# Key selection on the later half of the rows, on half as many index columns, with the bars moved between partitions by transfers

## Chip, cores, metric

One Trainium2 chip, one of its cores. The metric is the device time of one launch in microseconds, the median of several runs. The trace is one execution, profiled. The engines are named as the profile names them: PE (matrix products; PEld its weight loads), DVE (vector), ACT (scalar functions), POOL and SP (here SP only issues transfers).

## What is computed

Six residual blocks on x of 64 batches, 64 rows, 256 features. The change is in the fifth, a self-attention that keeps only some keys for each row and head. It is cut here to that:

```python
q_I = (x @ W_Iq).reshape(Bx, Tx, IH, DI)             # IH = 4 index heads, DI = 32
k_I = (x @ W_Ik).reshape(Bx, Tx, IH, DI)
w = jax.nn.sigmoid(x @ W_Iw)
match_gate = jax.nn.sigmoid(einsum('bthd,bshd->bhts', q_I, k_I) + gate_bias)
imp = repeat(w^T[..., None] * match_gate, H // IH, axis=1) * sigmoid(head_bias)   # H = 16
var_t = jnp.var(where(causal, imp, 0), axis=-1)
k_t = clip(floor(K_BASE * var_t / avg_V), K_MIN, K_MAX)      # 128, 32, 256
sel_scores = where(causal, imp, -inf); sel_scores = where(s < SINK, inf, sel_scores)
keep the k_t largest keys of each row and head
scores = where(sel & causal, q @ k^T / sqrt(HD), -1e30)
out = (softmax(scores) @ v) * sigmoid(x @ W_go);  return out @ W_o
```

At least 32 keys are kept, so a row with at most 32 causal keys keeps them all: of a batch's 64 rows the first 32 select nothing.

## The kernel before

Three phases follow each other; the last one (functions `round_c` of the four engines) holds the fourth to sixth block and goes through 32 rounds of two batches, 128 rows on the 128 partitions. It is software-pipelined by hand: one call of `round_c(r, cross, own, ahead)` does the "own" part of round r (selection, masked attention, output) and the "cross" part of round r+1 (context attention, then the "head": projections and index gates for the next call's own part). The first call has the cross part alone, the last the own part alone; 31 calls have both. Each engine has its own instruction stream in the order written, and waits on semaphores.

For the own part the index gates of 128 rows stand as `match` (4 heads x 64 keys per partition); `imp`, `dev`, `z` and `barred` have 16 x 64 columns per partition (16 heads). `own_keep` makes the number of keys to keep and `z`. `own_drop(n)` runs four times a round; each finds the eight lowest values of each of 16 heads (MAX8 on negated values), spares those that must stay, and overwrites the others (MATCH_REPLACE8, which the trace shows with a MATCH_VALUE_LOAD before each). Before each of the first three drops' successors DVE does `biased(t)` of the cross part: it adds the position bias to the score bank of head group t (`scores(t)` on PE) and takes the maximum, which ACT's exponentials wait for. After `biased(3)` come the last drop, `own_barred` (bars from `z`, added to the scores `e3`, then maximum and subtraction), and `cross_result`, which scales the context output `o2` for PE's `rows`. `carry` is a one-column copy ahead of each loop of drops.

On PE `head_index` and `head_match` make the index logits, `own_projection` comes after them, and `head_gates` makes the output gate and, as four more columns, the logits of `w`. On ACT `head_match` takes the exponential of `match_w` and the Square of `dev`; `head_scores` stands behind it and moves the two transposes of `qk_pad`. SP issues per round the loads of context and x for round r+2 and the store of round r.

Of the kernel before, what the change touches and what calls it, by code (L numbers as in the profile page):

```python
# [10 lines left out]
P = 128  # L11
# [55 lines left out]
def perceiver_kernel(nc, x, ctx, L0x, L0a, ffn, L1x, L1a, L1f, consts, out):  # L67
# [10 lines left out]
    with stack:  # L78
# [38 lines left out]
        gate_bias = sb("gate_bias", [IH])  # L117
        head_gate = sb("head_gate", [J, T])
# [3 lines left out]
        causal = sb("causal", [SQ])  # L122
        excluded = sb("excluded", [SQ])
# [103 lines left out]
        out_gate = C("out_gate", [D + IH])  # L227
        v_gate = C("v_gate", [BPR, D])
        v3 = C("v3", [BPR, D])
        match_w = C("match_w", [IH * SQ + IH])  # L230
        match = match_w[:, 0:IH * SQ].rearrange("p (h s) -> p h s", h=IH)
        weight = match_w[:, IH * SQ:]
        carrier = C("carrier", [1])
        imp = C("imp", [J, T, SQ])
        dev = C("dev", [J, T, SQ])
        mean3 = C("mean3", [J, T])
        keep_n = C("keep_n", [J, T])
        no_drop = C("no_drop", [H, DROPS])
        z = C("z", [H, SQ])
        low8 = C("low8", [H, 8])  # L240
# [67 lines left out]
        s3_moved = act_event(sem("s3_moved"), 1)  # L308
        barred_added = dve_event(sem("barred_added"), 1)
# [6 lines left out]
        c_step = dve_event(sem("c_step"), 25)  # L316
# [3 lines left out]
        match_ps = banks[:, 0:J, SK:SK + SQ]  # L320
# [142 lines left out]
        def _(sp):  # L463
# [52 lines left out]
            for j in range(J):  # L516
                load(head_gate[:, j, :], L1a["head_bias"].rearrange("(t j) -> j t", j=J)[j].partition_broadcast(P),
                     c_small_loaded, allow_slow_non_contiguous=True)
# [110 lines left out]

            def store_c(r):  # L630
# [13 lines left out]
            store_c(ROUNDS - 2)  # L644
            store_c(ROUNDS - 1)
# [62 lines left out]
        def _(pe):  # L708
# [235 lines left out]
            pe.wait_ge(c_small_loaded, 16 * (3 + J))  # L944
# [116 lines left out]
            def round_c(r, cross, own, ahead):  # L1061
# [145 lines left out]
                def head_match():  # L1207
# [1012 lines left out]
```

## Time and profile before

| what | us |
|---|---|
| median of 3 runs | 5467.11 |
| lowest, highest run | 5458.37, 5470.1 |
| span of the profiled execution (first to last instruction) | 5464.3 |
| last phase, from some 3040 us on | 2424 |

The run time of the profiled execution is not listed apart from its span. In the rows below, times are in microseconds from the span's start; "busy" of an engine counts its instructions, not its waits; PEclk is the granted clock of PE as a share of full speed.

### The profile page before, as it was taken

What the parts mean: (1) busy time and instruction counts of PE and PEld (TensorE: products, weight loads), DVE (VectorE), ACT (ScalarE), POOL (GpSimd) and SP (SyncE); (2) the same over time, 40 slices, a digit from 0 to 9 for tenths busy, and PEclk for the clock granted to TensorE, in tenths of its full rate; (3) what the DMA queues carried; (4) which work ended last, traced back from release to release, by engine and by line L of the source; (5) the groups of instructions that cost most, each with busy time, mean ns of one, the idle gap of its engine ahead of it and who ended that gap; (6) DMA issues with size and microseconds to landing.
All of it is one profiled execution on the core that took longest, in us unless ns stands there. A gap on an engine that the chain in (4) does not pass through costs nothing.

```text
span 5464.3 us, 100920 instructions
## 1 busy us (share of the span) xinstructions
PE 4468.2 (82%) x36706; PEld 2928.8 (54%) x36706; DVE 3106.6 (57%) x11013; ACT 1663.8 (30%) x4196; POOL 128.0 (2%) x234
## 2 busy tenths in 40 slices
PE   4899999999999999999577777777777777777775
PEld 2555555555555555555355555555555555555553
DVE  1333334333333333334345488888888888888887
ACT  1222232222222222222122233333333333333332
POOL 0000000000000000000000000000000000000000
PEclk9899999999999999999799877777777777777776
DMA  3100000000000000000210100000000000000000
GB/s 79 23 12 12 7 11 12 12 7 11 12 12 7 11 12 12 7 11 4 73 40 29 32 6 12 12 12 12 12 12 6 12 12 12 12 12 12 6 12 4
DMA packets 107394, 83.74 MB, mean 15 GB/s; under 512 B 33568, under 2 KB 106576, under 8 KB 106832
## 3 DMA queue, kind: packets, MB, share of 16 engines
q1 hardware_dynamic: 107344, 83.07, 5.4%
q8 instruction: 31, 0.51, 0.0%
q14 instruction: 19, 0.16, 0.0%
HBM read 70.44 MB, written 12.60 MB: 15 GB/s over the span
## 4 chain that ended last, share of the span: by engine, by line
issue 92%; PE 3%; POOL 2%; DVE 1%; SPq 1%; ACT 1%; DMA 0%; POOLq 0%; ACTq 0%; DVEq 0%
PE banks L1098 1%; SPq L468 1%; PE banks L750 1%; POOL rstd L663 0%; DMA avg_inv<-in_L_attn_variance_ema 0%; POOL c_rstd L690 0%; POOL rstd L667 0%; POOL rstd L686 0%; PE banks L981 0%; PE banks L1024 0%; PE banks L1050 0%; POOL b_rstd L679 0%; PE banks L1090 0%; DVE z L2057 0%; DVE low L2051 0%
## 5 line engine op out<-in xcount | busy, mean ns | idle before, releaser
L750 PE MATMUL banks<-cT,wkv 128*128 128x512 f32 x1024 | 511.1, 622 | 5.6 <-ACT kT L1365 4.8
L750 PE MATMUL banks<-wkv,cT 128*128 128x512 f32 x1024 | 479.8, 601 | 9.8 <-ACT oT L1365 7.8
L1384 ACT ACTIVATE probs<-banks,neg_max 128x256 f32<-128x256 f32 x512 | 238.3, 470 | 610.4 <-DVE neg_max L1704 610.3
L2057 DVE MATCH_REPLACE8 z<-low,z 128x64 f32<-128x64 f32 x2048 | 399.3, 209 | 0.0
L1711 DVE COPY probsT<-banks 128x512 f32<-128x512 f32 x256 | 177.1, 692 | 382.6 <-PE banks L816 382.6
L1704 DVE TENSOR_REDUCE neg_max<-banks 128x2 f32<-128x512 f32 x256 | 177.1, 692 | 297.3 <-PE banks L806 297.3
L806 PE MATMUL banks<-kT,qT 64*64 64x256 f32 (+1 forms) x2048 | 329.1, 409 | 0.8 <-DVE cT L1681 0.8
L1365 ACT ACTIVATE v<-banks 128x512 f32<-128x512 f32 x192 | 114.7, 597 | 700.0 <-PE banks L750 536.2
L750 PEld LDWEIGHTS banks<-cT,wkv 128*128 128x128 f32 x1024 | 174.4, 190 | 231.9 <-issue 219.4
L1098 PE MATMUL banks<-ccT,wk 128*128 128x512 f32 x512 | 264.7, 653 | 25.4 <-ACT ccT L1500 25.0
L750 PEld LDWEIGHTS banks<-wkv,cT 128*128 128x128 f32 x1024 | 182.0, 190 | 177.8 <-issue 154.5
L2051 DVE MAX8 low<-z 128x8 f32<-128x64 f32 x2048 | 270.7, 210 | 0.0
L1521 ACT ACTIVATE probs<-probs,neg_max 128x256 f32<-128x256 f32 x512 | 252.7, 499 | 49.7 <-DVE neg_max L1964 49.7
L1090 PE MATMUL banks<-ident,probs 128*128 128x128 f32 x1024 | 154.7, 299 | 122.4 <-ACT probs L1521 122.4
L1177 PEld LDWEIGHTS banks<-v,probs2T 128*64 128x64 f32 x4096 | 180.4, 181 | 66.8 <-issue 61.8
L1090 PEld LDWEIGHTS banks<-ident,probs 128*128 128x128 f32 x1024 | 121.7, 151 | 158.0 <-issue 144.8
L806 PEld LDWEIGHTS banks<-kT,qT 64*64 64x64 f32 (+1 forms) x2048 | 127.2, 145 | 137.3 <-issue 125.5
L816 PEld LDWEIGHTS banks<-ident,probs 128*128 128x128 f32 x1024 | 125.1, 141 | 128.5 <-issue 126.6
L1090 PE MATMUL banks<-ident,qk_pad 128*128 128x128 f32 x256 | 54.6, 352 | 169.5 <-ACT qk3T L1500 169.5
L828 PE MATMUL banks<-v,probsT 128*64 128x64 f32 x4096 | 187.6, 231 | 3.9
L1177 PE MATMUL banks<-v,probs2T 128*64 128x16 f32 x4096 | 190.1, 240 | 0.0
L750 PE MATMUL banks<-xnT,wq 128*128 128x128 f32 x1024 | 181.5, 359 | 0.6 <-ACT xnT L1365 0.6
(272 smaller groups left out, 8116.0 us busy)
## 6 DMA issues: line engine op xcount, KB each, us to landing
c_in<-in_ctx SPq DMA_DIRECT2D x32, 512.0 KB, 3.7
cc_in<-in_ctx SPq DMA_DIRECT2D x32, 512.0 KB, 3.7
x_in<-in_x SPq DMA_DIRECT2D x32, 128.0 KB, 2.0
x_after_a<-x_out SPq DMA_DIRECT2D x32, 128.0 KB, 1.7
f<-in_L_ffn_f SPq DMA_DIRECT2D x1, 4096.0 KB, 12.8
f<-in_L_ffn_f SPq DMA_DIRECT2D x2, 2048.0 KB, 22.6
xb_in<-x_after_a SPq DMA_DIRECT2D x32, 128.0 KB, 2.0
xnbT<-x_after_a SPq DMA_DIRECT2D x32, 128.0 KB, 2.1
```

The source lines that it names most:

```text
L750: last = pe.matmul(bank[:, cols], lhs(h), rhs(h), start=h == 0, stop=h == DH - 1)
L806: last = pe.matmul(s_ps[toks, i % 2, hh, :], qT[rows, i, toks], kT[rows, i, b * SK:(b + 1) * SK], start=True, stop=True)
L828: last = pe.matmul(o_ps[b * SQ:(b + 1) * SQ, cols], probsT[:, i % 2, hh, kk, b * SQ:(b + 1) * SQ], v[:, b * KT + kk, cols], start=kk == 0, ...
L1090: last = pe.transpose(bank[:, t * P:(t + 1) * P], src[:, (base + t) * P:(base + t + 1) * P], ident[:, :])
L1098: last = pe.matmul(bank[:, cols], lhs(h), rhs(h), start=h == 0, stop=h == DH - 1)
L1177: last = pe.matmul(o2_ps[b * SQ:(b + 1) * SQ, cols], probs2T[:, t % 2, j, kk, b * SQ:(b + 1) * SQ], v2[:, b * KT + kk, cols], start=kk == ...
L1384: last = act.activation(probs[:, i % 2, hh, :], s_ps[:, i % 2, hh, :], ACT.Exp, bias=neg_max[:, n:n + 1], accum_out=row_sum[:, n:n + 1])
L1521: last = act.activation(probs2[:, t % 2, j, :], probs2[:, t % 2, j, :], ACT.Exp, bias=neg_max2[:, t, j:j + 1], accum_out=row_sum2[:, t, j: ...
L1704: dve.tensor_reduce(neg_max[:, 2 * i:2 * i + 2], s_ps[:, i % 2], AX, ALU.max, negate=True).then_inc(max_ready.sem, 1)
L1711: dve.tensor_copy(probsT[:, i % 2].rearrange("p a b c -> p (a b c)"), pT_ps)\
L2051: last = dve.max(low8[:, h, :], z[:, h, :])
L2057: last = dve.match_replace(z[:, h, :], low8[:, h, :], z[:, h, :], DROPPED)
```

## The change

The first 32 rows of each batch get a fixed causal bar, written once before the phase (`early_causal` into `barred`). The later 32 rows of both batches make 64 rows; they are laid out twice, so that partitions 0 to 63 hold index heads 0 and 1 and partitions 64 to 127 index heads 2 and 3 (`SIDES` = 2, `IG` = 2). `match`, `imp`, `dev`, `z`, `no_drop` and `low8` get half as many columns, and each drop works on 8 heads per partition. The weight logits come from PE into this layout by eight small products in `head_match`, and go from PSUM to DVE directly. The bars of the later rows are made in `late_bar` in the split layout; SP moves them into `barred` with four transfers per round (one for each side and batch), and DVE waits for these (`bars_moved`) in `own_masked` ahead of the add. The last drop and the bars stand ahead of `biased(2)`; the add, maximum and subtraction stay behind `biased(3)`.

```diff
+SIDES = 2
+IG = IH // SIDES
+HK = H // SIDES
+LATE = SQ - K_MIN
...
-        out_gate = C("out_gate", [D + IH])
+        out_gate = C("out_gate", [D])
-        imp = C("imp", [J, T, SQ])
+        imp = C("imp", [J, IG, SQ])
-        z = C("z", [H, SQ])
+        z = C("z", [HK, SQ])
+        late_bar = C("late_bar", [J, IG, SQ])
...
+        weight_ps = banks[:, IG, SK:SK + IG]
...
+            def move_bars(r):
+
+                sp.wait_ge(late_barred.sem, late_barred.at(r, 1))
+                for k in range(SIDES):
+                    for b in range(BPR):
+                        sp.dma_start(barred[b * SQ + K_MIN:(b + 1) * SQ, :, k * IG:(k + 1) * IG, :],
+                                     late_bar[k * SQ + b * LATE:k * SQ + (b + 1) * LATE, :, :, :]).then_inc(bars_moved.sem, 16)
...
                 load_c_context(r + 2)
                 load_c_x(r + 2)
+                move_bars(r)
                 store_c(r)
...
                     for b in range(BPR):
-                        for j in range(J):
-                            rows = slice(HS * j, HS * (j + 1))
-                            toks = slice(b * SQ, (b + 1) * SQ)
-                            last = pe.matmul(match_ps[toks, j, :], index_qk[rows, 0, toks], index_qk[rows, 1, toks],
+                        toks, late = slice(b * SQ, (b + 1) * SQ), slice(b * SQ + K_MIN, (b + 1) * SQ)
+                        for k in range(SIDES):
+                            to = slice(k * SQ + b * LATE, k * SQ + (b + 1) * LATE)
+                            for h in range(DH):
+                                pe.matmul(weight_ps[to, :], cxnT[:, h, late], w_iw[:, h, k * IG:(k + 1) * IG],
+                                          start=h == 0, stop=h == DH - 1)
+                        for i in range(IH):
+                            rows = slice(HS * i, HS * (i + 1))
+                            k, g = i // IG, i % IG
+                            to = slice(k * SQ + b * LATE, k * SQ + (b + 1) * LATE)
+                            last = pe.matmul(match_ps[to, g, :], index_qk[rows, 0, late], index_qk[rows, 1, toks],
                                              start=True, stop=True)
...
-                    fill("head_left", products([(lambda h: cxnT[:, h, :], lambda h: wgo3[:, h, :], slice(0, D)),
-                                                (lambda h: cxnT[:, h, :], lambda h: w_iw[:, h, :], slice(D, D + IH))]))
+                    fill("head_left", product(lambda h: cxnT[:, h, :], lambda h: wgo3[:, h, :], slice(0, D)))
...
-                    act.activation(out_gate[:, D:], left[:, D:D + IH], ACT.Copy)
...
+            dve.tensor_copy(barred[:, :, :, :].rearrange("p j t s -> p (j t) s"), bc(z[:, 0, :], 1, H)).then_inc(c_setup, 1)
...
                     dve.wait_ge(match_made.sem, match_made.at(r + 1, 1))
+                    dve.tensor_scalar(weight, weight_ps, LEAST, None, ALU.max)
                     dve.tensor_tensor(match, match_ps, bc(gate_bias[:, :], 2, SQ), ALU.add).then_inc(match_read.sem, 1)
...
                     carry()
-                    for h in range(H):
+                    for h in range(HK):
                         last = dve.max(low8[:, h, :], z[:, h, :])
...
                 def own_barred():
-                    then(dve.tensor_scalar(flat(barred), z[:, :, ::-1], BARRED_BELOW, -1e30, ALU.is_le, ALU.mult))
-
+                    dve.tensor_scalar(flat(late_bar), z[:, :, ::-1], BARRED_BELOW, -1e30, ALU.is_le, ALU.mult)\
+                       .then_inc(late_barred.sem, 1)
+                    dve.wait_ge(late_barred.sem, late_barred.at(r, 1))
+
+                def own_masked():
+
+                    dve.wait_ge(bars_moved.sem, bars_moved.at(r, 16 * SIDES * BPR))
                     dve.wait_ge(s3_moved.sem, s3_moved.at(r, 1))
...
                     if own and t < T - 1:
                         own_drop(t)
+                        if t == T - 2:
+                            own_drop(T - 1)
+                            own_barred()
                     if cross:
                         biased(t)
                 if own:
-                    own_drop(T - 1)
-                if own:
-                    own_barred()
+                    own_masked()
```

How the program's order changes is seen at three places of a round with both parts; rows that only set registers are left out.

DVE, before, from the third drop's replacements to the scaling of `o2` (`probs` rows are `biased`, `low` and `z` rows a drop):

```order
L2057 MATCH_REPLACE z<-low,z 128x64 x16
L1962 TENSOR_TENSOR probs<-banks,rel 128x1024
L1964 TENSOR_REDUCE neg_max<-probs 128x4
L2051 MAX low<-z 128x8 x16
L2054 TENSOR_TENSOR low<-low,no_drop 128x128
L2061 TENSOR_SCALAR barred<-z 128x1024
L2064 TENSOR_TENSOR e<-e,barred 128x1024
L2066 TENSOR_REDUCE m<-e 128x16
L2067 TENSOR_TENSOR e<-e,m 128x1024
L1970 TENSOR_TENSOR o<-banks,row_sum 128x256
```

The two `probs` rows stand twice there (`biased(2)` and `biased(3)`), and the last drop and the bars come after both. The same place of DVE in the changed program:

```order
L2087 MATCH_REPLACE z<-low,z 128x64 x8
L2081 MAX low<-z 128x8 x8
L2084 TENSOR_TENSOR low<-low,no_drop 128x64
L2091 TENSOR_SCALAR late_bar<-z 128x512
L1992 TENSOR_TENSOR probs<-banks,rel 128x1024
L1994 TENSOR_REDUCE neg_max<-probs 128x4
L2099 TENSOR_TENSOR e<-e,barred 128x1024
L2101 TENSOR_REDUCE m<-e 128x16
L2102 TENSOR_TENSOR e<-e,m 128x1024
L2000 TENSOR_TENSOR o<-banks,row_sum 128x256
```

The third drop's replacements are followed at once by the last drop (its own replacements are the first row again) and the bars; both `biased` come after these.

PE, before, from the query and key projections of the head to the value gates (`w_iw` is the weight product, `wo` the own projection):

```order
L1098 MATMUL banks<-w_qk,cxnT 128x512 x2
L1098 MATMUL banks<-cxnT,w_index 128x128 x4
L1216 MATMUL banks<-index_qk 64x64 x8
L1098 MATMUL banks<-wo,o3T 128x256 x2
L1098 MATMUL banks<-wgo,cxnT 128x256 x2
L1098 MATMUL banks<-w_iw,cxnT 128x4 x2
L1230 MATMUL banks<-wgv,cxnT 64x256 x8
```

PE, the same place after:

```order
L1120 MATMUL banks<-w_qk,cxnT 128x512 x2
L1120 MATMUL banks<-cxnT,w_index 128x128 x4
L1239 MATMUL banks<-w_iw,cxnT 32x2 x4
L1245 MATMUL banks<-index_qk 32x64 x4
L1239 MATMUL banks<-w_iw,cxnT 32x2 x4
L1245 MATMUL banks<-index_qk 32x64 x4
L1120 MATMUL banks<-wo,o3T 128x256 x2
L1120 MATMUL banks<-wgo,cxnT 128x256 x2
L1258 MATMUL banks<-wgv,cxnT 64x256 x8
```

The weight products moved from behind `wgo` to ahead of the index match, and from two of 128 rows to eight of 32.

SP, the body of the loop over rounds after the change:

```order
L635 DMA cc_in<-in_ctx 128x4x256
L640 ISA [waits c_x_copied]
L640 DMA cx_in<-x_after_b 128x256
L647 DMA barred<-late_bar 32x4x128 [waits late_barred]
L647 DMA barred<-late_bar 32x4x128 x3
L652 ISA [waits c_out_ready]
L652 DMA out<-cx_out 128x256
```

The four `barred` rows are new; the rest is as before.

## Rows read from the trace of the kernel before

**Rows 1.** Busy time by engine (sum, count), PEclk, DMA share, GB/s: last phase.
```profile
3040.00:5464.00 2424.00, 1818.43 (x16513) 1255.73 (x16512) 1939.09 (x8654) 851.28 (x2176) 53.70 (x97) 0.77 0.04 11
```

**Rows 2.** One line of the kernel: count, duration in ns (min/median/max), first and last start.
```profile
L2044 DVE SCALAR_TENSOR_TENSOR z<-imp,excluded x32: 1224/1226/1226, 3138.7 to 5414.2; 128x1024 f32<-128x1024 f32 x32
```

**Rows 3.** Timeline: start, duration, engine, line, operation, count, idle time before and releaser.
```profile
4008.55 0.42 ACT L1541 ACTIVATE match_w<-match_w 128x260 f32<-128x260 f32 x1
...
4016.05 1.06 ACT L1543 ACTIVATE dev<-dev 128x1024 f32<-128x1024 f32 x1 [7.08 <-DVE dev L2023]
...
4017.02 0.58 ACT L1500 ACTIVATE qk3T<-banks 128x512 f32<-128x512 f32 x1
...
4017.65 1.09 PE L1090 MATMUL banks<-ident,qk_pad 128*128 128x128 f32 x4 [5.23 <-ACT qk3T L1500]
```

**Rows 4.** Timeline of ACT, PE and DVE, middle of the same round.
```profile
4047.66 0.51 ACT L1521 ACTIVATE probs<-probs,neg_max 128x256 f32<-128x256 f32 x1 [0.67 <-DVE neg_max L1964]
...
4053.88 1.09 PE L1090 MATMUL banks<-ident,probs 128*128 128x128 f32 x8 [2.76 <-ACT probs L1521]
4054.90 3.38 PE L1177 MATMUL banks<-v,probs2T 128*64 128x16 f32 x64
...
4060.42 0.42 DVE L1970 TENSOR_TENSOR o<-banks,row_sum 128x256 f32<-128x256 f32 x1
...
4060.90 0.69 PE L1090 MATMUL banks<-ident,o 128*128 128x128 f32 x2 [2.62 <-DVE o L1970]
```

**Rows 5.** Timeline of DVE: the first drop of the round and `biased(0)`.
```profile
4022.36 2.12 DVE L2051 MAX8 low<-z 128x8 f32<-128x64 f32 x16
...
4024.91 0.08 DVE L2057 MATCH_VALUE_LOAD z<-low,z 128x8 f32 x1
...
4028.42 1.23 DVE L1962 TENSOR_TENSOR probs<-banks,rel 128x1024 f32<-128x1024 f32 x1 [0.32 <-PE banks L1156]
```

**Rows 6.** Groups of instructions: busy us in all, mean ns, idle before.
```profile
L2017 DVE RECIPROCAL match_w<-match_w 128x260 f32<-128x260 f32 x32 | 56.9, 1778 | 1.1
...
L2020 DVE TENSOR_TENSOR imp<-match_w,head_gate 128x1024 f32<-128x1024 f32 x32 | 39.2, 1225 | 1.1
...
L2040 DVE TENSOR_TENSOR no_drop<-keep_n,drop_below 128x512 f32<-128x512 f32 x32 | 22.1, 692 | 1.1
...
L2018 DVE TENSOR_TENSOR match_w<-match_w 128x256 f32<-128x256 f32 x32 | 13.6, 425 | 1.1
```

**Rows 7.** Timeline of PE: products with few moving columns.
```profile
4003.86 0.50 PE L1098 MATMUL banks<-w_iw,cxnT 128*128 128x4 f32 x4
...
4044.15 1.13 PE L1177 MATMUL banks<-v,probs2T 128*64 128x16 f32 x32
```

**Rows 8.** Timeline of SP: the loads for round r+2.
```profile
4019.15 0.38 SPq L623 DMA_DIRECT2D cc_in<-in_ctx  x1
4019.72 0.35 SPq L628 DMA_DIRECT2D cx_in<-x_after_b  x1
```

**Rows 9.** Transfers by tile: count, KB of each, median us from issue to landing.
```profile
cx_in<-x_after_b SPq DMA_DIRECT2D x32, 128.0 KB, 3.5
out<-cx_out SPq DMA_DIRECT2D x32, 128.0 KB, 1.7
...
w_qk<-in_L_attn_W_q SPq DMA_DIRECT2D x1, 256.0 KB, 4.2
```

**Rows 10.** Timeline of PE, the last call.
```profile
5444.47 1.11 PE L1090 MATMUL banks<-ident,e 128*128 128x128 f32 x4 [30.20 <-ACT e L1563]
```

**Rows 11.** Slices of 2 us of the round, columns as in rows 1.
```profile
4018.00:4020.00 2.00, 1.31 (x42) 0.91 (x42) 1.84 (x5) 0.60 (x1) 0.00 (x0) 0.50 0.19 66
...
4054.00:4056.00 2.00, 2.00 (x34) 1.83 (x35) 1.97 (x18) 1.08 (x2) 0.00 (x0) 0.82 0.00 0
```

**Rows 12.** Timeline of PE: one shape at two places of the round.
```profile
4022.62 3.78 PE L1098 MATMUL banks<-xn2T,wq 128*128 128x128 f32 x16 [0.94 <-ACT xn2T L1500]
...
4072.88 1.05 PE L1098 MATMUL banks<-cxnT,w_index 128*128 128x128 f32 x8
```

More of the change, by code:

```diff
@@ L226, in perceiver_kernel @@
         qk3T = C("qk3T", [2, T, P])
-        out_gate = C("out_gate", [D + IH])
+        out_gate = C("out_gate", [D])
         v_gate = C("v_gate", [BPR, D])
         v3 = C("v3", [BPR, D])
-        match_w = C("match_w", [IH * SQ + IH])
-        match = match_w[:, 0:IH * SQ].rearrange("p (h s) -> p h s", h=IH)
-        weight = match_w[:, IH * SQ:]
+        match_w = C("match_w", [IG * SQ + IG])
+        match = match_w[:, 0:IG * SQ].rearrange("p (g s) -> p g s", g=IG)
+        weight = match_w[:, IG * SQ:]
         carrier = C("carrier", [1])
-        imp = C("imp", [J, T, SQ])
[L235 to L238, printed above, removed]
-        z = C("z", [H, SQ])
-        low8 = C("low8", [H, 8])
+        imp = C("imp", [J, IG, SQ])
+        dev = C("dev", [J, IG, SQ])
+        mean3 = C("mean3", [J, IG])
+        keep_n = C("keep_n", [J, IG])
+        no_drop = C("no_drop", [HK, DROPS])
+        z = C("z", [HK, SQ])
+        low8 = C("low8", [HK, 8])
+        late_bar = C("late_bar", [J, IG, SQ])
         barred = C("barred", [J, T, SQ])
@@ L642, in _ @@
                 load_c_x(r + 2)
+                move_bars(r)
                 store_c(r)
-            store_c(ROUNDS - 2)
-            store_c(ROUNDS - 1)
+            for n in (ROUNDS - 2, ROUNDS - 1):
+                move_bars(n)
+                store_c(n)
             sp.wait_ge(c_x_stored.sem, c_x_stored.at(ROUNDS, 0))
@@ L1535, in head_gates @@
                     act.wait_ge(o3_ready.sem, o3_ready.at(r + 1, 0))
-                    act.activation(out_gate[:, D:], left[:, D:D + IH], ACT.Copy)
-                    act.activation(out_gate[:, 0:D], left[:, 0:D], ACT.Tanh, scale=0.5).then_inc(head_left_moved.sem, 1)
+                    act.activation(out_gate[:, :], left[:, 0:D], ACT.Tanh, scale=0.5).then_inc(head_left_moved.sem, 1)
                 def head_match():
@@ L2018, in head_index @@
                     then(dve.tensor_tensor(match, match, bc(weight, 2, SQ), ALU.mult), "cross")
-                    then(dve.tensor_tensor(match, match, bc(causal[:, :], 1, IH), ALU.mult), "cross")
+                    then(dve.tensor_tensor(match, match, bc(causal[:, :], 1, IG), ALU.mult), "cross")
                     then(dve.tensor_tensor(imp[:, :, :, :], bc(match, 1, J), bc(head_gate[:, :, :], 3, SQ), ALU.mult), "cross")
@@ L2039, in own_keep @@
                     then(dve.tensor_scalar(keep_n[:, :, :], keep_n[:, :, :], float(K_MIN), None, ALU.max))
-                    then(dve.tensor_tensor(no_drop[:, :, :], bc(flat2(keep_n), 2, DROPS), bc(drop_below[:, :], 1, H), ALU.is_ge))
+                    then(dve.tensor_tensor(no_drop[:, :, :], bc(flat2(keep_n), 2, DROPS), bc(drop_below[:, :], 1, HK), ALU.is_ge))
                     then(dve.tensor_scalar(no_drop[:, :, :], no_drop[:, :, :], -100.0, None, ALU.mult))
-                    then(dve.scalar_tensor_tensor(z[:, :, :], flat(imp)[:, :, ::-1], TINY, bc(excluded[:, :], 1, H), ALU.max,
+                    then(dve.scalar_tensor_tensor(z[:, :, :], flat(imp)[:, :, ::-1], TINY, bc(excluded[:, :], 1, HK), ALU.max,
                                                   ALU.subtract, reverse1=True))
@@ L2055, in own_drop @@
                     carry()
-                    for h in range(H):
+                    for h in range(HK):
                         last = dve.match_replace(z[:, h, :], low8[:, h, :], z[:, h, :], DROPPED)
@@ L2184, in shape_constants @@
     rows = np.arange(P)
-    query, keys = (rows % SQ)[:, None], np.arange(SQ)[None]
+    keys = np.arange(SQ)[None]
+    query = (K_MIN + rows % LATE)[:, None]
     return {
```

34 lines of the change are left out of this document (21 added, 13 removed).

## Prediction

> **What bounds the kernel now.** The stages first [rows 1]: in the last phase VectorE (DVE) is busy 1939 of 2424 us (80%), TensorE (PE) 1818 (75%) at a mean granted clock of 0.77, so neither is a wall by itself. The change touches this phase alone. One line that runs once a round gives the round: 32 runs from 3138.7 to 5414.2 us are 31 steps of 73.4 us [rows 2]. In that time the three engines hand work round in a ring (index logits, sigmoid, gates, scores, exponentials, outputs, projection, next index logits), so a DVE instruction is worth its time only where PE or ScalarE (ACT) waits for it. I looked for those places in the timeline of the round from 4000 us. There are three:
> - after the index gates, PE waits 5.23 us for the second transpose of qk_pad; ACT moves the first one late, because it stands behind the Square, which waits for dev [rows 3];
> - ACT waits 0.67 us for the third score maximum, since DVE was in a drop [rows 4];
> - PE waits 2.62 us for o at 4060.90, because DVE still has the last drop, the bars and three passes over e3 ahead of it [rows 4].
> Elsewhere in that stretch PE and ACT wait for each other (2.76 us for the exponentials before the transposes at 4053.88 [rows 4]), and a DVE that comes early gains nothing there.
>
> **What the change takes from DVE.** One drop now runs from its first MAX8 at 4022.36 to 4028.10, where DVE begins to wait (4028.42 less 0.32): 5.75 us, of which 16 MAX8 take 2.12 and, from 4024.91, the 16 pairs of load and replace 3.19 [rows 5]. With 8 of each they take half, and the small add and the copies stay: about 3.05, so 2.7 less, four times, 10.8 us. A pass over 128x1024 takes 1.225 and one over 128x512 0.692 [rows 6]: 0.53 less for each of imp, mean, dev (1.6), keep_n, z (1.07). The reciprocal of 260 columns takes 1.778 [rows 6]; for 130 I take half, 0.89 less (not under 0.6 less if a third of it is fixed). no_drop goes from 512 to 256 columns, from 0.692 to 0.425 [rows 6]; the bars and no_drop's factor, which shrink alike, are taken at the same 0.27 and half of it: 0.67 less. Two passes over match and two small ones are put at 0.35, a third of what two such passes of 0.425 take. In all 15.3 us of DVE a round. This is not the gain; the gain is what the three waits give back.
>
> **First wait.** On its way lie the reciprocal (0.89), two match passes and the +1 (0.35), imp, mean and dev (1.6): 2.8 us. ACT's exponential shrinks from 0.42 to about 0.28, its Square from 1.06 to 0.60 (as a 128x512 move takes, 0.58) [rows 3]: 0.6. Together 3.4 us earlier, all inside PE's wait, which falls from 5.23 to 1.8. The scores, the x transposes, the queries and scores(0) behind it are PE and ACT work, so the whole 3.4 arrives. DVE stays ahead of it: the keep steps (1.5 less) and one drop (2.7 less) on top of 2.8 bring it to biased(0) before PE's scores(0), for which it waited 0.32 already [rows 5].
>
> **Second and third.** Two drops stand before biased(2) now. Counted in old times, biased(0) frees DVE near 4030.9 (4028.42 and two passes of 1.22). Before, one drop, biased(1) and another drop follow: 5.75 + 2.5 + 5.75 = 14.0. After, three drops, biased(1) and the bars: 9.2 + 2.5 + 0.45 = 12.1. So biased(2) comes 1.9 earlier, and ACT's 0.67 goes. After biased(3), near 4048, only the add, the maximum and the subtraction on e3 are left, 3.7 us, over by 4052; out3 ends at 4058.28 (4054.90 and 3.38) [rows 4]. DVE then scales o at once: its 0.42 and two hand-overs leave PE about 0.5 of the 2.62, so 2.1 less.
>
> **What it adds.** Eight weight products (16 PE records, 32 stationary columns, 2 moving) stand before the index match, in front of wo, for which DVE waits. No row has this shape. Sixteen-column products over 64 stationary columns go at 1.13/32 = 0.035 us each, the old weight product over 128 columns at 0.50/4 = 0.125 [rows 7]. So 0.57 to 2.0 us; I take 0.57, the nearer shape. Against it stand the old product behind wgo (0.50) and ACT's small copy (some 0.1), on the same path: net nothing; at the upper bound +1.4 a round.
>
> The four transfers a round stand on SP's queue behind the loads of round r+2, which SP issues early in the round [rows 8], and ahead of this round's store, which nobody waits for until the next round's end. The trace has no transfer from SBUF to SBUF. Two issues follow each other by 0.57 us [rows 8]; a 128 KB store lands 1.7 us after its issue, cx_in, right behind a 512 KB load, 3.5 [rows 9]. With four issues that is 4.0 to 5.8 us from the bars' end; if each waited for the one before, 4 x 1.7 + 0.6 = 7.4. I take 4.6. What hides it: biased(2) and biased(3), 4.9 us, and then, until ACT is free for the exponential of e3 (behind the move of the last transposes, near 4055), another 4: 8.9 in all. Behind the waiting add on DVE stand the reciprocal and the scaling of o, due near 4057.6, 2.6 us later still. So both ends cost nothing. A page of the Trainium skill ("SBUF — State Buffer", "Can I just issue two DMAs to hit both halves?") says that two transfers in flight serialise instead of adding up; by that 7.4 would be nearer than 4.6, and the sum the same.
>
> **Sum.** 3.4 + 0.67 + 2.1 + 0 = 6.2 us a round, 31 rounds: 192 us. The first call has only the index chain: 3.4. In the last there is no cover: PE waits 30.20 us for e3 [rows 10]; there keep, drops and bars give 12.6 and the exposed transfers take 4.6 back: 8. Start-up: four more issues of 0.4 against half the elements to load, put at nothing. 5464.3 - 203 = 5261 us of span; the median of the runs shown (5467.1) lies 2.8 above the span, so **5264 us**.
>
> **The clock.** PE's clock falls to 0.50 (1.2 GHz) twice in this round: it is there in the slice from 4018, after the 5.23 us wait, and falls in the slice from 4054, after the 2.76 us wait [rows 11]. The sum keeps both. The second stays, since nothing in the wait before it changes. The first is open. What lies in it: the queries, 16 records in 3.78 us, where 8 of the same shape take 1.05 after 4072.88, mostly at full clock (1.7 saved) [rows 12], and, put at the same share, scores(0), the first half of the values and the qk_pad and x transposes: 2.0 more, 3.7 us a round.
>
> **Rivals.**
> - *The first dip vanishes* with its wait (1.8 us for 5.23): 9.9 a round, 307 + 11 less: **5149 us**. For it: the wait loses two thirds. Against: before the queries PE has only transposes and small products, and the other dip came after no more than 2.76 us, with transposes round it. I give 0.20. The skill ("TensorE: Matmul & The Clock Gate", "HAM oscillation") states that a PE that waits between bursts starts each burst at half clock, and that closing the gap keeps it warm; it speaks for this rival; the trace agrees in that each dip stands behind a long wait, and cannot say whether 1.8 us is short enough.
> - *All DVE time counts*: 15.3 x 31 + 11, less than now: **4982 us**. Against it, the ring: PE and ACT hold it elsewhere. 0.05.
> - *The transfers come late* (slower). If each of the four takes 4.2, as the 256 KB weight load does [rows 9], one after the other, the bars land 16.8 after their making, 7.9 beyond the cover: DVE's add, o, and the projection wait, and a round costs 7.9 - 6.2 = 1.7 more, 53 in 31; the last call loses 12.2 more than the 11 of the ends: about **5521 us**. It decides from 15.1 us on; below that the change still gains. 0.04.
> - *Half the gain*: the dips move onto denser work (w_idx, wgv) or weight products cost 2.0: 3 to 4.8 a round, **5310 to 5365 us**. 0.11.
>
> **Numbers.** Forecast 0.60 (5225 to 5310: the weight products' bounds, half a dip either way). For 8 in 10 the range takes in the first rival and the upper part of the last: 5140 to 5325. Slower by over 0.2% (11 us, about what these runs tell from no change): 0.04; the same: 0.01; faster: 0.95.
>
> **What would show it.** Right: round step near 67 us, PE's wait before the second qk_pad transposes near 2 us, before o near 0.5, no DVE wait at the add of the bars, DVE now waiting for scores, o2 and wo. Wrong: DVE idle before that add; the match later than 1.5 us after index_qk is moved; a clock with one dip a round, or three.

## The result and the profile after

The changed kernel takes 5283.2 us (median of 4 runs, 5279.3 to 5288.5) against 5465.2 for the kernel before on the same chip (5458.4 to 5470.1): ratio 0.9669, 95% interval 0.9657 to 0.9681. Forecast were 5264 us, 5140 to 5325 and faster, so sign, range and size (203 us forecast, 182 measured) hold. What is left to explain is 5.3 us a round for 6.2, and a start that came out shorter.

Kernel after, the last phase as in [rows 1], and the line that runs once a round as in [rows 2]:

```profile
3040.00:5277.00 2237.00, 1801.90 (x16848) 1239.17 (x16846) 1453.22 (x5578) 824.47 (x2144) 53.50 (x97) 0.78 0.06 16
```

```profile
L2074 DVE SCALAR_TENSOR_TENSOR z<-imp,excluded x32: 691/693/694, 3123.8 to 5235.1; 128x512 f32<-128x512 f32 x32
```

DVE loses a quarter of its busy time (1939 to 1453 us; 15.1 us a round over the 31 steps, 15.3 forecast) and the round goes from 73.4 to 2111.3 / 31 = 68.1 us. The span is 5277.5 in place of 5464.3: of the 186.8 less, 164.2 lie in the 31 steps, 7.7 behind the last z (50.1 to 42.4), 14.9 ahead of the first (3138.7 to 3123.8).

Kernel after, timeline of the round from 4005 us, the places of [rows 3], [rows 4] and [rows 5]:

```profile
4006.08 0.63 ACT L1570 ACTIVATE dev<-dev 128x512 f32<-128x512 f32 x1 [4.32 <-DVE dev L2053]
4006.62 0.58 ACT L1528 ACTIVATE qk3T<-banks 128x512 f32<-128x512 f32 x1
4007.25 0.66 PE L1112 MATMUL banks<-ident,qk_pad 128*128 128x128 f32 x4 [1.94 <-ACT qk3T L1528]
...
4017.22 1.23 DVE L1992 TENSOR_TENSOR probs<-banks,rel 128x1024 f32<-128x1024 f32 x1 [3.19 <-PE banks L1178]
...
4035.94 0.51 ACT L1549 ACTIVATE probs<-probs,neg_max 128x256 f32<-128x256 f32 x1
...
4038.58 1.21 DVE L2099 TENSOR_TENSOR e<-e,barred 128x1024 f32<-128x1024 f32 x1
...
4042.94 1.09 PE L1112 MATMUL banks<-ident,probs 128*128 128x128 f32 x8 [2.76 <-ACT probs L1549]
...
4047.21 0.42 DVE L2000 TENSOR_TENSOR o<-banks,row_sum 128x256 f32<-128x256 f32 x1 [4.11 <-PE banks L1199]
...
4047.69 0.69 PE L1112 MATMUL banks<-ident,o 128*128 128x128 f32 x2 [0.59 <-DVE o L2000]
```

All three waits are where the prediction put them: 1.94 before the second qk_pad transposes (1.8 forecast), none before the third exponentials, 0.59 before o (0.5). The add of the bars at 4038.58 has no wait. DVE now waits for PE, 3.19 for scores(0) and 4.11 for the outputs. The clock falls twice in this round, as it did in the round read before the change: it is 0.50 from 4012 to 4020 and from 4046 to 4060.

Kernel after, timeline of PE at the index match, timeline of SP, and that transfer's row (count, KB, median us to landing), as in [rows 7] and [rows 9]:

```profile
4062.38 0.30 PE L1239 MATMUL banks<-w_iw,cxnT 128*32 128x2 f32 x8 [0.47 <-ACT index_qk L1528]
4062.61 0.31 PE L1245 MATMUL banks<-index_qk 32*32 32x64 f32 x8
4062.85 0.30 PE L1239 MATMUL banks<-w_iw,cxnT 128*32 128x2 f32 x8
4063.08 0.31 PE L1245 MATMUL banks<-index_qk 32*32 32x64 f32 x8
...
4032.54 2.62 SPq L647 DMA_DIRECT2D barred<-late_bar  x4
...
barred<-late_bar SPq DMA_DIRECT2D x128, 64.0 KB, 2.1
```

The two blocks of weight products take 0.23 us each up to the next start (0.57 forecast for both). The four issues follow each other by 0.65 us (2.62 for all four), and the last one lands 2.1 after its own issue, which makes 4.1 from the bars to their arrival (4.6 forecast). In `halves_only` (below), where nothing covers them, DVE waits 4.2 a round for them. The page of the Trainium skill that the prediction weighed ("SBUF — State Buffer", "Can I just issue two DMAs to hit both halves?") says that transfers in flight serialise. If each of the four had waited for the whole of the one before, four times 2.1 would make 8.4; the trace shows 4.1. Whether their bytes went one after another within this time no run shows.

### The profile page after: what moved, and what is told of

Same layout as the page of the kernel before. It is cut to its first block, busy times and chain, and to the rows that moved or that the text cites. A ratio compares the mean times of both kernels' runs of the same rounds, so it can differ in the third digit from the quotient of the medians.

```text
span 5277.5 us, 98720 instructions
## 1 busy us (share of the span) xinstructions
PE 4457.5 (84%) x37090; PEld 2916.9 (55%) x37090; DVE 2622.7 (50%) x7943; ACT 1636.5 (31%) x4164; POOL 127.5 (2%) x234
## 4 chain that ended last, share of the span: by engine, by line
issue 92%; PE 3%; POOL 2%; SPq 1%; DVE 1%; ACT 1%; DMA 0%; POOLq 0%; ACTq 0%; DVEq 0%
PE banks L1120 1%; SPq L477 1%; PE banks L772 1%; POOL rstd L685 0%; POOL c_rstd L712 0%; POOL rstd L689 0%; PE banks L1003 0%; POOL rstd L708 0%; PE banks L1046 0%; PE banks L1112 0%; PE banks L1072 0%; POOL b_rstd L701 0%; PE banks L1199 0%; ACT probs L1549 0%; DMA avg_inv<-in_L_attn_variance_ema 0%
## 5 line engine op out<-in xcount | busy, mean ns | idle before, releaser
L1120 PE MATMUL banks<-ccT,wk 128*128 128x512 f32 x512 | 245.6, 613 | 28.6 <-ACT ccT L1528 25.1
L1112 PE MATMUL banks<-ident,probs 128*128 128x128 f32 x1024 | 142.8, 283 | 122.6 <-ACT probs L1549 122.6
L1992 DVE TENSOR_TENSOR probs<-banks,rel 128x1024 f32<-128x1024 f32 x128 | 156.7, 1224 | 177.6 <-PE banks L1178 170.7
L2087 DVE MATCH_REPLACE8 z<-low,z 128x64 f32<-128x64 f32 x1024 | 200.6, 209 | 0.0
L1199 PEld LDWEIGHTS banks<-v,probs2T 128*64 128x64 f32 x4096 | 168.2, 170 | 54.2 <-issue 52.6
L1199 PE MATMUL banks<-v,probs2T 128*64 128x16 f32 x4096 | 177.9, 233 | 0.2 <-issue 0.2
L850 PEld LDWEIGHTS banks<-v,probsT 128*64 128x64 f32 x4096 | 152.3, 137 | 45.8 <-issue 37.5
```

The lines of the kernel that those rows point to most:

```text
L850: last = pe.matmul(o_ps[b * SQ:(b + 1) * SQ, cols], probsT[:, i % 2, hh, kk, b * SQ:(b + 1) * SQ], v[:, b * KT + kk, cols], start=kk == 0, ...
L1112: last = pe.transpose(bank[:, t * P:(t + 1) * P], src[:, (base + t) * P:(base + t + 1) * P], ident[:, :])
L1120: last = pe.matmul(bank[:, cols], lhs(h), rhs(h), start=h == 0, stop=h == DH - 1)
L1199: last = pe.matmul(o2_ps[b * SQ:(b + 1) * SQ, cols], probs2T[:, t % 2, j, kk, b * SQ:(b + 1) * SQ], v2[:, b * KT + kk, cols], start=kk == ...
L1992: dve.tensor_tensor(probs2[:, t % 2], s2_ps, rel[:, J * t:J * (t + 1), :], ALU.add).then_inc(s2_read.sem, 1)
L2087: last = dve.match_replace(z[:, h, :], low8[:, h, :], z[:, h, :], DROPPED)
```

## Where 5.3 a round comes from

Groups of PE instructions over the 31 steps (busy us in all, mean ns of one record | idle us before, and what ended it), and the stretch itself. Kernel before:

```profile
L1098 PE MATMUL banks<-ccT,wk 128*128 128x512 f32 x480 | 247.0, 650 | 23.8 <-ACT ccT L1500 23.5
...
L1098 PE MATMUL banks<-wv,ccT 128*128 128x256 f32 x496 | 141.6, 448 | 0.0
...
L1156 PE MATMUL banks<-k2T,q2T 32*64 32x256 f32 x1984 | 94.2, 438 | 56.0 <-DVE probs L1962 30.8 <-ACT q2T L1500 22.9 <-issue 0.7
...
L1090 PE MATMUL banks<-ident,qk_pad 128*128 128x128 f32 x248 | 52.8, 352 | 162.3 <-ACT qk3T L1500 162.3
...
L1098 PE MATMUL banks<-cxnT,w_index 128*128 128x128 f32 x248 | 39.7, 313 | 0.0
...
L1090 PE MATMUL banks<-ident,o 128*128 128x128 f32 x62 | 21.3, 447 | 51.0 <-DVE o L1970 51.0
...
3138.70:5414.20 2275.50, 1738.68 (x15958) 1202.59 (x15942) 1871.81 (x8365) 821.09 (x2102) 50.55 (x92) 0.77 0.03 10
```

Kernel after:

```profile
L1120 PE MATMUL banks<-ccT,wk 128*128 128x512 f32 x480 | 229.2, 610 | 26.9 <-ACT ccT L1528 23.6
...
L1120 PE MATMUL banks<-wv,ccT 128*128 128x256 f32 x496 | 164.1, 502 | 0.0
...
L1120 PE MATMUL banks<-xn2T,wq 128*128 128x128 f32 x496 | 116.9, 430 | 31.2 <-ACT xn2T L1528 31.2
...
L1178 PE MATMUL banks<-k2T,q2T 32*64 32x256 f32 x1984 | 99.5, 461 | 27.5 <-ACT q2T L1528 22.9 <-DVE probs L1992 3.8 <-issue 0.7
...
L1120 PE MATMUL banks<-cxnT,w_index 128*128 128x128 f32 x248 | 52.0, 383 | 0.0
L1112 PE MATMUL banks<-ident,qk_pad 128*128 128x128 f32 x248 | 44.4, 309 | 60.3 <-ACT qk3T L1528 60.3
...
L1112 PE MATMUL banks<-ident,o 128*128 128x128 f32 x62 | 21.3, 446 | 18.2 <-DVE o L2000 18.2
...
3123.80:5235.10 2111.30, 1733.11 (x16341) 1195.24 (x16327) 1403.29 (x5389) 795.07 (x2072) 50.36 (x92) 0.79 0.06 15
```

Divided by 31: the wait at qk_pad falls by 3.29, the scores' wait for DVE by 0.87 (PE waits there for the same late `biased` as ACT does for the third maximum; ACT's wait falls by 1.4), the wait for o by 1.06: 5.2 together. PE's busy time falls by 0.18. So what is missing was lost at o: 1.06 for 2.1. The round that the prediction read had the long wait of [rows 4] and no wait of PE at the scores; the next one has it the other way round:

```profile
4118.94 0.69 PE L1156 MATMUL banks<-k2T,q2T 32*64 32x256 f32 x16 [1.91 <-DVE probs L1962]
...
4134.14 0.69 PE L1090 MATMUL banks<-ident,o 128*128 128x128 f32 x2 [0.60 <-DVE o L1970]
```

Kernel before, the round after the one from 4000 us. From the fourth of its 31 rounds to the thirtieth, 0.6 and 2.6 take turns at o, so the mean is 51.0 / 31 = 1.65, and 2.62 was worth half. In the rounds with 0.6, PE has waited 1.9 for DVE at the scores.

The busy time that stays the same is a balance. The values (448 to 502 ns a record) and w_index (313 to 383) now lie longer at half clock, the key products (650 to 610) and the qk_pad transposes (352 to 309) shorter. The keys show what the one round read could not: before, the clock falls a third time in every second round, behind the wait of 1.91 at the scores (it is 0.53 from 4120 to 4122, and 1.00 at this place one round earlier). After the change it stays up there.

**The start.** First product of PE, kernel before, kernel after, and run `start` (below):

```profile
59.76 1.25 PE L945 MATMUL banks<-rel 32*16 32x320 f32 x2 [59.76 <-DMA avg_inv<-in_L_attn_variance_ema]
```

```profile
50.21 1.24 PE L967 MATMUL banks<-rel 32*16 32x320 f32 x2 [50.21 <-DMA avg_inv<-in_L_attn_variance_ema]
```

```profile
41.80 1.24 PE L964 MATMUL banks<-rel 32*16 32x320 f32 x2 [41.80 <-DMA avg_inv<-in_L_attn_variance_ema]
```

PE starts 9.55 us earlier, with half the single elements of head_gate loaded ahead of avg_inv; that it is these loads which hold PE, `start` shows. The prediction put this at nothing. How much of it reaches the first z is not shown: 9.55 and the 3.4 forecast for the first call would be 12.9 of the 14.9 ahead of it, but in `start` PE begins 8.4 earlier still and the first z comes only 4.9 earlier (3118.9), and in nine runs with the start of the changed kernel it lies between 3122.6 and 3131.8.

## The experiments

For each run the step of a round (from the line of z) and, over the same 31 steps, PE's idle and busy time a round (span less busy, and busy, of the stretch as above, by 31) and its granted clock:

| kernel | median us | ratio to before (95%) | step | PE idle | PE busy | clock |
|---|---|---|---|---|---|---|
| before | 5465.2 | 1 | 73.40 | 17.3 | 56.1 | 0.77 |
| after | 5283.2 | 0.9669 (0.9657, 0.9681) | 68.11 | 12.2 | 55.9 | 0.79 |
| halves_only | 5325.7 | 0.9754 (0.9739, 0.9769) | 69.35 | 14.7 | 54.6 | 0.80 |
| move_only | 5722.7 | 1.0481 (1.0465, 1.0497) | 81.67 | 22.1 | 59.6 | 0.73 |
| chain_long | 5294.3 | 0.9696 (0.9681, 0.9710) | 68.34 | 14.3 | 54.1 | 0.82 |
| wait_long | 5319.9 | 0.9738 (0.9722, 0.9754) | 69.31 | 14.7 | 54.6 | 0.80 |
| square | 5185.3 | 0.9492 (0.9479, 0.9505) | 64.88 | 11.1 | 53.8 | 0.82 |
| bars_late | 5284.9 | 0.9674 (0.9659, 0.9688) | 68.17 | 12.2 | 56.0 | 0.79 |
| bars_later | 5392.0 | 0.9868 (0.9853, 0.9883) | 71.63 | 15.9 | 55.7 | 0.78 |
| drop_out | 5279.1 | 0.9665 (0.9650, 0.9680) | 68.12 | 12.1 | 56.0 | 0.79 |
| start | 5275.3 | 0.9656 (0.9643, 0.9669) | 68.24 | 12.2 | 56.0 | 0.79 |
| fill_one | 5223.7 | 0.9559 (0.9543, 0.9575) | 66.26 | 8.9 | 57.4 | 0.86 |
| best_fill | 5065.6 | 0.9273 (0.9257, 0.9288) | 61.52 | 9.5 | 52.0 | 0.94 |
| best_fit | 4988.5 | 0.9136 (0.9117, 0.9155) | 59.04 | 7.0 | 52.0 | 0.96 |

(Before stands with its median beside after; beside the others it was 5459.4 to 5464.6. In the last three, busy holds products that nobody reads.)

**The two parts apart.** `halves_only` undoes the move in the changed kernel, `move_only` makes it in the kernel before:

```diff
-                        if t == T - 2:
-                            own_drop(T - 1)
-                            own_barred()
                     if cross:
                         biased(t)
                 if own:
+                    own_drop(T - 1)
+                    own_barred()
                     own_masked()
```

> The changed kernel (5283 us, round step 68.1) with the last drop and the bars put back behind biased(3), so that only the halving is left. Theory of the prediction (the halving pays in the index chain, the move pays the second and third wait): biased(3) ends near 4038.6 in the round from 4005 us, then a drop of 3.05, bars 0.45, transfers 4.7 that nothing hides any more, and three passes of 1.22: o is scaled near 4051 in place of 4047.2, so 3.7 more a round, 31 x 3.7 = 115, about 5398 us (5370 to 5430). Rival, the order counts for nothing: 5283 +- 10. Rival, exposed transfers are dearer than 4.7 (one after the other, 7.4 or more): 5480 or more.

> The kernel before (5465 us, round step 73.4) with its last drop, full width, and its bars moved ahead of biased(2), no halving and no transfers. Theory: three full drops and the bars (3 x 5.75 + 0.7) stand before biased(2), which comes 6.4 later than before (0.67 of a wait was there already), while PE's 2.62 us before o goes: about 4.3 more a round, 133 in 31 rounds, near 5600 us (5560 to 5640). So the move pays only with drops of half the length. Rival, the move alone carries the second and third wait: 31 x 2.8 less, 5378 us.

The halving alone gives 4.05 a round, and the move adds 1.24 to it; on its own the move costs 8.3. Groups of PE, as above, for `halves_only`, its add of the bars on DVE, and groups of PE for `move_only`:

```profile
L1120 PE MATMUL banks<-wv,ccT 128*128 128x256 f32 x496 | 146.7, 460 | 0.0
...
L1120 PE MATMUL banks<-cxnT,w_index 128*128 128x128 f32 x248 | 39.0, 310 | 0.0
L1112 PE MATMUL banks<-ident,qk_pad 128*128 128x128 f32 x248 | 38.9, 280 | 60.4 <-ACT qk3T L1528 60.4
...
L1112 PE MATMUL banks<-ident,o 128*128 128x128 f32 x62 | 21.4, 448 | 98.0 <-DVE o L2000 98.0
```

```profile
L2099 DVE TENSOR_TENSOR e<-e,barred 128x1024 f32<-128x1024 f32 x31 | 38.0, 1225 | 130.2 <-DMA barred<-late_bar 130.2
```

```profile
L1156 PE MATMUL banks<-k2T,q2T 32*64 32x256 f32 x1984 | 113.7, 524 | 235.7 <-DVE probs L1962 212.1 <-ACT q2T L1500 22.9 <-issue 0.7
...
L1090 PE MATMUL banks<-ident,o 128*128 128x128 f32 x62 | 21.3, 446 | 18.4 <-DVE o L1970 18.4
```

In `halves_only` o waits 3.16 a round, 2.57 more than after: the wait that I expected, at two thirds of its size. Half of it comes back in busy time, -1.3, of which the values are 0.56 and w_index 0.42. In `move_only` the wait for o goes (1.65 to 0.59) and the scores wait 6.84 for DVE where it was 0.99: 5.8 more, where 6.4 was forecast. The other 3.5 are busy time at a clock of 0.73. So the direction of both was right. Both sizes missed: by what busy time did in the two, and in `halves_only` by a shorter wait as well.

**The first wait made longer.** `chain_long` lengthens the index chain, `wait_long` ACT's work ahead of the first qk3T move alone:

```diff
-                    then(dve.tensor_tensor(imp[:, :, :, :], bc(match, 1, J), ...), "cross")
+                    for _ in range(4):
+                        then(dve.tensor_tensor(imp[:, :, :, :], bc(match, 1, J), ...), "cross")
```

```diff
                     act.activation(dev[:, :, :, :], dev[:, :, :, :], ACT.Square).then_inc(dev_squared.sem, 1)
+                    for n in range(5):
+                        act.activation(spare_row[:, n, :], wo3[:, :, :].rearrange("p a b -> p (a b)"), ACT.Copy)
```

> The changed kernel with the pass that makes imp (128x512, 0.69) done four times in place of once: 3 x 0.72 = 2.17 us more in the index chain between the sigmoid and dev, everything else as it is. Theory (this chain sets PE's wait before the second qk_pad transposes, one for one): 32 x 2.17 = 69 more, 5352 us (5335 to 5365), that wait near 4.1 us. Rival, the ring is held elsewhere once the wait is below 2 us: 5283 +- 10. Rival, a longer wait makes the clock fall earlier, onto lighter work: less than 50 more.

> The changed kernel with five copies of 128x512 on ACT (0.6 us each, into rows that nobody reads) between the Square and the first move of qk3T: PE's wait before the second qk_pad transposes goes from 1.94 to about 5.0 us, as it was before the change, and nothing else is added; DVE is not held. Theory of the prediction (the wait arrives one for one): 3.0 x 32 = 96 more, 5379 us. Rival that the run with the longer chain suggests (a longer wait is followed by a shorter stretch at half clock, which gives most of it back; there 2.17 cost 0.23 a round): 0.3 to 0.6 a round, 5290 to 5303 us, with the value products behind it near 3.7 us in place of 5.5.

The wait itself arrives one for one: it is 4.12 in `chain_long` (127.8 / 31), 2.18 more than after, and idle time grows by 2.05. But the time grows by only 0.2%, because busy time falls by 1.83. Groups of PE, `chain_long`, and the wait in `wait_long`:

```profile
L1120 PE MATMUL banks<-xn2T,wq 128*128 128x128 f32 x496 | 115.5, 427 | 29.4 <-ACT xn2T L1528 29.4
L1120 PE MATMUL banks<-wv,ccT 128*128 128x256 f32 x496 | 115.3, 386 | 0.0
...
L1112 PE MATMUL banks<-ident,qk_pad 128*128 128x128 f32 x248 | 39.0, 280 | 127.8 <-ACT qk3T L1528 127.8
```

```profile
L1113 PE MATMUL banks<-ident,qk_pad 128*128 128x128 f32 x248 | 43.4, 303 | 142.7 <-ACT qk3T L1529 142.7
```

The values take 386 ns a record, 502 after: the half-clock stretch behind the wait is over before them, while the queries (427) lie in it as before. In `wait_long` the wait is 4.60 (5.0 was meant), idle time 2.46 more, busy time 1.26 less, the time 0.7% more. The theory of the chain forecast 69 and 96 us where 11 and 37 came, so it fails as a price of the whole step, though not as a price of the wait. The rival of `chain_long` that gave less than 50 holds; the one of `wait_long`, 7 to 20 us, does not. That the clock falls onto lighter work in `chain_long` is shown (the own scores take 321 ns a record for 271), why its stretch is shorter there is not.

**The first wait made shorter.**

```diff
-                    act.wait_ge(dev_ready.sem, dev_ready.at(r + 1, 1))
-                    act.activation(dev[:, :, :, :], dev[:, :, :, :], ACT.Square).then_inc(dev_squared.sem, 1)
                 def head_scores():
                     move("head_left", qk3T[:, 0], parts=T, scale=HD ** -0.5)
+                    act.wait_ge(dev_ready.sem, dev_ready.at(r + 1, 1))
+                    act.activation(dev[:, :, :, :], dev[:, :, :, :], ACT.Square).then_inc(dev_squared.sem, 1)
```

> The changed kernel with ACT's Square of dev put between the two moves of qk3T in place of ahead of both. Theory (PE's wait of 1.94 us before the second qk_pad transposes is the Square standing in front of the first move): the move can start at 4005.4 in place of 4006.62, the second transposes 1.05 to 1.2 earlier, Square itself starts no later; 1.1 x 31 = 34 less, 5249 us (5243 to 5262), the wait near 0.8. Rival, DVE is late next (keep and the first drop before biased(0), where DVE now has 3.19 us of slack): nothing gained, 5283. Rival, with the wait below 1 us the first clock dip goes as well: 34 + up to 31 x 3.7 less, near 5140.

Groups of PE, `square`:

```profile
L1120 PE MATMUL banks<-wv,ccT 128*128 128x256 f32 x496 | 129.0, 418 | 0.0
L1120 PE MATMUL banks<-xn2T,wq 128*128 128x128 f32 x496 | 109.4, 411 | 32.3 <-ACT xn2T L1528 32.3
...
L1112 PE MATMUL banks<-ident,qk_pad 128*128 128x128 f32 x248 | 38.9, 280 | 21.3 <-ACT qk3T L1528 21.3
```

The wait falls to 0.69 (21.3 / 31), 1.25 less, and 98 us go, between the theory (34) and the rival in which the first dip goes too (near 143): of 3.2 a round 1.1 is idle time, 2.1 is busy time. The dip is not gone; the queries still take 411 ns a record (430 after), but the values are down to 418.

**How late the bars may come.** SP waits for one more event before it sends, `max2_ready` in `bars_late`, `probs2_ready` in `bars_later`:

```diff
                 sp.wait_ge(late_barred.sem, late_barred.at(r, 1))
+                if cross:
+                    sp.wait_ge(max2_ready.sem, max2_ready.at(r + 1, T))
```

> The changed kernel with SP sending the four transfers only after the fourth score maximum of the next batch is made (biased(3) over), 6.1 us later. They land near 4.7 + 6.1 = 10.8 us after the bars in place of 4.7. By the prediction's cover of 8.9 us this costs 1.9 a round, 59 in 31: 5342 us. By the trace of the changed kernel the exponential of e3 may come as late as the end of outputs (o is due at 4047.2, three passes and a reciprocal of 3.95 before it, so bars landed by 4043.2, 10.7 after their making): 0 to 0.2 a round, 5283 to 5290 us. A wait of DVE at the add of bars of about 4.8 us must show in every round either way.

> The same, but sent only after the fourth exponentials (probs(3) ready on ACT, near 4042.8): bars land near 4047.5, 15 us after their making. By the prediction (cover 8.9, break-even with the whole gain of a round at 15.1): 6.1 more a round, 189 in 31, 5472 us, no better than the kernel before. By the cover of 10.7 read from the trace after: 4.3 more, 133, 5416 us. If DVE's add and what is behind it does not hold PE at o: 5283.

Add of the bars on DVE over the 31 steps, `bars_late`, then `bars_later`, and there PE's wait for o:

```profile
L2101 DVE TENSOR_TENSOR e<-e,barred 128x1024 f32<-128x1024 f32 x31 | 38.0, 1225 | 126.5 <-DMA barred<-late_bar 126.5
```

```profile
L2101 DVE TENSOR_TENSOR e<-e,barred 128x1024 f32<-128x1024 f32 x31 | 38.0, 1225 | 255.1 <-DMA barred<-late_bar 255.1
...
L1114 PE MATMUL banks<-ident,o 128*128 128x128 f32 x62 | 21.4, 448 | 129.7 <-DVE o L2002 129.7
```

With 126.5 / 31 = 4.1 us of wait at the add a round `bars_late` takes as long as the changed kernel. With 8.2, `bars_later` loses 3.5 a round, as PE's wait for o grows by 3.6 (4.18 for 0.59). In the changed kernel DVE comes to the add 6.1 after the bars are made, so the bars of these two runs arrive about 10.1 and 14.3 after their making, earlier than the 10.8 and 15 expected, which counted 4.7 for the four transfers. The cover is then 14.3 less 3.5, near 10.8: what the trace after gave (10.7), not the 8.9 of the prediction, which let the cover end at the exponential of e3. Bars that come 14.3 late cost less than the whole gain.

**DVE time that no longer counts, and the start.** `drop_out` leaves out `own_drop(T - 1)`. `start` loads the head biases as one row:

```diff
-                    load(head_gate[k * SQ:(k + 1) * SQ, j, :], L1a["head_bias"].rearrange("(t j) -> j t", j=J)[j, ...])
+            load(head_row[:, :], L1a["head_bias"].partition_broadcast(P), c_small_loaded)
...
+                side = head_row[half, :].rearrange("p (t j) -> p j t", j=J)[:, :, k * IG:(k + 1) * IG]
+                last = dve.tensor_scalar(head_gate[half, :, :], side, LEAST, None, ALU.max)
```

> The changed kernel without its fourth drop (the keys that the last eight positions would take away stay), which takes 3.2 us of DVE out ahead of biased(2). Theory (behind the change DVE is ahead of PE and ACT there, biased(2) waits 0.22 for the bars and biased(3) 0.97 for PE): 0 to 0.2 a round, and 3.2 in the last call, where nothing covers it: 5274 to 5280 us. Rival, every us of DVE still counts: 3.2 x 32 = 102 less, 5181 us.

> The changed kernel with head_gate loaded by one transfer of 16 neighbouring elements per partition into a row of its own, and sorted into place by the clamp on DVE (two instructions for one), in place of eight transfers of single elements. Theory (the start-up waits for these eight loads and for avg_inv behind them, 6.3 us from issue to landing): avg_inv is issued near 39 and lands 2 to 3 later, PE's first product starts near 41.5 in place of 50.2 us, 8.7 less: 5274.5 us (5271 to 5278). Rival, phase A waits next for something else that lands as late: 5283 +- 3.

3.1 us less of DVE a round (1403 to 1307 us in 31) leaves the step at 68.12: at this place DVE time no longer counts, and the rival that every us of it does falls. `start` moves PE's first product to 41.80, 8.4 earlier; its median is 8 lower than that of after, but the intervals overlap, so this is shown in the trace of the start and not in the time.

**The clock by itself.** Products that nobody reads, on PE in front of its waits:

```diff
+                def spare(n):
+                    for _ in range(n):
+                        pe.matmul(proj2_ps, ident[:, :], wo3[:, 0, :], start=True, stop=True)
...
                         fill("head_left", transposes(qk_pad[:, n].rearrange("p t j c -> p (t j c)"), T))
+                        spare(8 if n == 0 else 2)
...
                 def queries():
+                    spare(4)
...
+                    if t == T - 1:
+                        spare(10)
                     pe.wait_ge(probs2_ready.sem, probs2_ready.at(r + 1, t + 1))
```

`fill_one` has the first two places, `best_fill` the third with the edits of `square` and `start`; `best_fit` has these edits too, all three places with 1, 1, 2 and 6 products, and two products ahead of the transposes of cxn.

> The changed kernel with 14 products of 128x256 on PE that nobody reads, in its waits ahead of the first clock dip: 8 (1.9 us at full clock) in the wait of 1.94, 2 in the one of 0.69 before the own scores, 4 in the one of 1.05 before the queries. If the dip comes from these waits, it goes: 1.7 less at the queries, 0.5 at scores(0), 1.6 at the values, 3.7 a round, 115 less, 5168 us. If it stays as it is, the fillers cost nothing at full clock and up to 0.9 a round at half clock: 5283 to 5311 us.

> The changed kernel with the Square between the two moves, the single load of the head biases, and 10 such products (2.3 us) in PE's wait of 2.76 before the transposes of the fourth exponentials. Without the products I expect 5178 (5185 less 8). If the second dip (17 us, from there to w_index) comes from this wait, it goes: 1.6 less at w_qk, 0.75 at w_index, 0.8 at the projection, near 1 at the own outputs and the transposes, 4 to 5 a round, 5025 to 5055 us. If it only starts later, onto the index match and the gates: 5150 to 5180. If it stays: 5178 to 5190.

> As best_fill (Square between the moves, the single load of the head biases, products that nobody reads in PE's waits), with their number fitted to the waits: one product takes 0.22 x 2 records = 0.45 us at full clock, not the 0.23 that I had counted, so the ten before the transposes of the fourth exponentials took 4.48 us of a wait of 2.76. Now 6 there (2.7), 1 between the two transposes of qk_pad, 1 before the own scores, 2 before the queries, 2 before the transposes of cxn (a wait of 1.14). Theory (what is left is 1.5 us of overrun and two short dips, on the queries 3.48 us and on w_qk 3.45): both dips go, 1.5 + 1.5 + 1.45 a round, 138 less than 5066: 4928 us (4910 to 4960). If fewer products no longer hold the clock at the fourth exponentials, the long dip is back: 5130 to 5180. If only the overrun goes: 5020.

Groups of PE over the 31 steps, `fill_one`, then `best_fit`:

```profile
L1266 PE MATMUL banks<-wo,ident 128*128 128x256 f32 x868 | 202.7, 379 | 0.0
...
L1120 PE MATMUL banks<-wv,ccT 128*128 128x256 f32 x496 | 115.3, 386 | 0.0
...
L1120 PE MATMUL banks<-xn2T,wq 128*128 128x128 f32 x496 | 60.4, 275 | 0.0
```

```profile
L1117 PE MATMUL banks<-w_qk,cxnT 128*128 128x512 f32 x124 | 71.5, 706 | 0.9 <-ACT cxnT L1534 0.5
L1117 PE MATMUL banks<-xn2T,wq 128*128 128x128 f32 x496 | 63.9, 282 | 5.5 <-ACT xn2T L1534 5.3
```

With filled waits the first dip is gone: queries 275 ns (430 after), values 386 (502). It gave 60 us in place of 115, in part because one such product is two records of 0.22 us, so that 8 took 3.62 us of a wait of 1.94. In `best_fill` the ten products took 4.48 of 2.76 and the round still fell to 61.5 (5066 us, 5025 to 5055 expected). Fitted to the waits, they leave the clock at 0.96, and the round at 59.04: the time is 5.6% less than that of the changed kernel, and 8.6% (8.45 to 8.83) less than before. Some 105 of these 295 us belong to the edits of `square` and `start`, by their own runs, which leaves some 190 for the products in all their places. `best_fit` expected 4928; w_qk at 706 ns on average (1054 after) shows that the low stretches are not quite gone. The Trainium skill ("TensorE: Matmul & The Clock Gate", "HAM oscillation") says that a PE that idles between bursts starts the next one cold, and that closing the gap avoids it; the runs agree where the gap is closed with products, and `square` shows that shortening the wait to 0.69 alone does not close it.

## Why the prediction was right, and where a step was off

- **First wait** (3.4): 3.29 measured. Right, as idle time.
- **Second** (0.67): 0.87. Right in what is waited for, and near in size by luck: PE had no wait there in the round read, and has 1.91 in every second round.
- **Third** (2.1): 1.06. Mis-sized: the 2.62 us were those of one round, and every second round has 0.6, after PE has waited 1.9 at the scores. This is the term that makes 5.3 of 6.2.
- **Weight products and transfers** (0): products 0.47, transfers 4.1 from the bars to landing, no wait at the add. Right; the cover is longer than 8.9.
- **The ends** (3.4 and 8): the last call gave 7.7. The start-up loads, put at nothing without a row for them, gave 9.55 at PE's first product.
- **Both dips kept**: right as a sum (busy -0.18), and this is in part luck. A third dip, which the round read does not have, went, and the first now covers more of the values. With the same first wait (1.95) `halves_only` has 1.3 less busy time, and kernels with that wait 1.3 to 2.7 us off have 1.3 to 2.1 less, so the sum could have come out some 2 us a round away.
- **First rival** (the first dip vanishes with a wait of 1.8): wrong; the dip is there after 1.94 and even after 0.69, and gone where the waits ahead of it are filled.

What stays open is why the first dip lasts longer after a wait of 1.94 than after one of 4.12 or 0.69. The runs show that it does, and on which products; they do not show by what rule. The wait alone does not set it. In `halves_only`, behind the same 1.95, the values take 460 ns a record in place of 502. And in the changed kernel itself the wait is 1.94 in every round, yet rounds of 67.8 and 68.8 us take turns: the qk_pad transposes behind the wait take 0.66 us in the round from 4005, at a clock of 1.00, and 1.08 in the next, where the clock is down already.

## What to carry to other kernels

Read a wait over all rounds, by its group's idle time over the count, before it is put into a sum: this ring of three engines had a period of two rounds. A wait that was taken from PE or given to it arrived one for one as idle time, but the products behind it moved against the clock, and that moved busy time by 1.3 to 2.1 us a round, as much as the waits themselves; so price the two apart. Where PE had to wait, products that nobody reads, fitted to five waits, gave some 190 us; shortening the first wait gave 98, and products that overran their three waits 60.

## What was not expected of the hardware

- A wait made 2.18 us longer cost 0.23 us a round: the half-clock stretch behind it (1.2 GHz) ended ahead of the value products (386 ns a record for 502).
- Four transfers of 64 KB from SBUF to SBUF, issued 0.65 us apart, each landed 2.1 us after its issue: 4.1 in all.
- Eight loads of 0.5 KB, in single elements, in front of a small one held back the whole start: avg_inv behind them landed 6.32 us after its issue, and PE's first product came 8.4 us earlier with one contiguous load in their place.
